# Writing out the step loops, turning the maxima first and sending their rows from the scalar engine's queue

## The chip, the cores and the metric

The kernel runs on one core of a Trainium2 chip. A core has a matrix engine (TensorE, PE in the profile), VectorE (DVE), ScalarE (ACT), GpSimd (POOL) and SyncE (SP, which here only issues DMAs), and 16 DMA engines that all queues share. The metric is the device time of one execution in microseconds (us). Before the change it is 2195.72 us, the median of 3 runs (2191.9 to 2201.74).

## What is computed

A block of cross attention and a mixture-of-experts layer over 128 sequences of 128 tokens, width 256:

```python
x = x + xattn(layernorm(x), ctx, Wq, Wk, Wv, Wo)     # 16 heads of width 16, softmax over the 128 keys
x = x + ffn(layernorm(x), Wg, bg, W1, b1, W2, b2)    # 16 experts, each token goes to its best one

# xattn
scores = einsum('bhid,bhjd->bhij', q, k) * scale
attn = softmax(scores, axis=-1)
out = einsum('bhij,bhjd->bhid', attn, v) @ Wo
# ffn: capacity 1024 tokens an expert, hidden width 1024
h = relu(einsum('ecd,edh->ech', buf, W1) + b1)
y = einsum('ech,ehd->ecd', h, W2) + b2
```

## The kernel before, in words

There are two phases. The attention phase handles the 128 sequences in 32 groups of 4. The expert phase handles 16 experts in 32 halves of 512 slots. Every engine has a program of its own, and semaphores order them.

The attention phase is a software pipeline. `step(st)` is one turn of it, and within it work for several groups stands side by side: `st.has(0)` guards work for the group c itself, `st.has(-1)` for the group before, `st.has(1)` to `st.has(4)` for later ones. `steps()` runs c from -3 to 32. The turns c = 1 to 26 are 13 iterations of a hardware loop with two turns in its body; the others are written out. In the loop, waits are against register values, and `wait_apart` puts a nop behind such a wait. `halves()` does the same in the expert phase, with four halves in the body of a loop of six iterations.

A turn of TensorE has two parts. `between_scores` (lines 861 to 925) does everything that isn't a score: transposes of On (`turn_on`), values, transposes of x and of the context, the transposes of the maxima M (L917), projections, and queries and keys for group c+2. Then comes the stretch of scores: `scores_by_key` (L995, the transposed scores of group c, for the exponentials), `scores_by_query` (L1012, the scores of group c+1, for the row maxima that VectorE takes at L625) and `weigh_values` (L1026). TensorE works in order, so each of these waits for the one ahead of it.

The maxima take a path of their own. L625 fills M while group c is `c+1` of the turn before. In the next turn TensorE turns M into rows (L917, into the bank psA[0], whose last reader is VectorE's `add_residual` of the turn before, so it first waits for x1_done), ScalarE writes their high part (L503, `Mparts[:, 0]`), VectorE their low part (L672), and two DMAs of 16 KB carry them into two rows of the stack `Qs` (L342, semaphore mrows_loaded). The first `scores_by_key` of the turn waits for these.

The stacks `Qs` and `Ks` hold queries and keys, split in parts, with double buffers. In turn c, SP waits until parts of group c+1 are stored and the last `scores_by_key` of turn c-1 is done (s2_done, for the buffer), and then issues 13 DMAs for group c+1: 12 of 256 KB (L330, L332) and a mask row (L336). The first `scores_by_query` of turn c waits for all 13 (stack_loaded), and it stands right behind the first `scores_by_key`. SP's queue is: the 13 stack loads, the wait for Mparts and its 2 DMAs (L342), the wait for the dispatch of group c-2 and the load of xr (L348), the store of x1 (L352), the stores of parts (L362), and the loads of x and context for group c+4 (L369, L370).

Of the kernel before, what the change touches and what calls it, by code (L numbers as in the profile page):

```python
# [56 lines left out]
class Step:  # L57


    def __init__(self, c, j=None):  # L60
        self.c, self.j = c, j

    def has(self, d, n=NG):

        return self.j is not None or 0 <= self.c + d < n

    def n(self, per, d, k=0):

        const = per * (self.c + d) + k
        return const if self.j is None else self.j * (2 * per) + const  # L70

    def half(self, per, d, k=0):

        const = per * ((self.c + d) // 2) + k
        return const if self.j is None else self.j * per + const
# [3 lines left out]


def wait_apart(eng, sem, value):


    eng.wait_ge(sem, value)
    if not isinstance(value, int):
        eng.nop(nofuse=True)
# [10 lines left out]
class Chain:  # L97
# [3 lines left out]
    def __init__(self, eng, sem, per_loop=0):  # L101
        self.eng, self.sem, self.n, self.per_loop, self.j = eng, sem, 0, per_loop, None
# [6 lines left out]
    def wait(self, n, apart=False):  # L109
        value = n if self.j is None else self.j * self.per_loop + n  # L110
        if apart:
            wait_apart(self.eng, self.sem, value)
        else:
            self.eng.wait_ge(self.sem, value)

    def link(self, ins, apart=False):
        self.wait(self.mark(ins), apart)

    def enter(self, j):
        self.j, self.n0 = j, self.n  # L120

    def leave(self, times):
        assert self.n - self.n0 == self.per_loop, (self.n - self.n0, self.per_loop)
        self.j, self.n = None, self.n0 + times * self.per_loop


def steps(eng, do, chain=None, first=-3, loop=(1, 13), last=NG):

    start, times = loop
    for c in range(first, start):  # L130
        do(Step(c))
    with eng.Fori(0, times) as j:
        if chain:
            chain.enter(j)
        do(Step(start, j))
        do(Step(start + 1, j))
        if chain:
            chain.leave(times)
    for c in range(start + 2 * times, last + 1):
        do(Step(c))  # L140


def attention_phase(nc, io, dr, sem, both):

    with ExitStack() as ctx:
# [147 lines left out]
        def _(sp):  # L293
# [10 lines left out]
            wait_apart(sp, maskrow_ready, 1)  # L304
# [10 lines left out]
            wait_apart(sp, empty_ready, 1)  # L315
# [4 lines left out]
            def step(st):  # L320
                if st.has(1):
                    p = st.par(1)
                    if not st.has(0):
                        wait_apart(sp, maskrow_stored, 16)
                        wait_apart(sp, stack_ones, 2)
                    wait_apart(sp, parts_stored[p], st.half(64, 1, 64))
                    if st.has(-1):
                        wait_apart(sp, s2_done, st.n(4 * G, 0))
# [5 lines left out]
                    row = dr["maskrow"].rearrange("(g b) s -> g (b s)", b=G)[st.n(1, 1) if st.j is None else bass.ds(st.n(1, 1), 1)]  # L334
                    row = row.rearrange("(a t) -> a t", a=1) if st.j is None else row
                    sp.dma_start(Ks[p][KROWS:KROWS + 1, :, :],  # L336
                                 row.rearrange("a (h t) -> a h t", h=1).broadcast_to([1, H, T])).then_inc(stack_loaded[p], 16)
                if st.has(0):
                    p = st.par(0)
                    wait_apart(sp, mparts_ready, st.n(1, 0, 1))  # L340
                    for i in range(2):
                        sp.dma_start(Qs[p][KROWS + 1 + i:KROWS + 2 + i, :, :], Mparts[:, i, :]).then_inc(mrows_loaded[p], 16)  # L342
                if st.has(0):
                    p = st.par(0)
                    if st.has(-2):
                        wait_apart(sp, x1_stored[p], st.half(16, -2, 16))
                        wait_apart(sp, dispatched[p], st.half(16 * G, -2, 16 * G))
                    sp.dma_start(xr[p][:, :, 0:D], x2d[:, bass.ds(st.n(G, 0), G), :]).then_inc(xr_loaded[p], 16)  # L348
                if st.has(-1):
                    p = st.par(-1)  # L350
                    wait_apart(sp, x1_done, st.n(G, 0))
                    sp.dma_start(out_sb[:, bass.ds(st.n(G, -1), G), :], xr[p][:, :, 0:D]).then_inc(x1_stored[p], 16)  # L352
                for i in emptied.get(st.c, ()) if st.j is None else ():
                    empty_rows(i)
                if st.has(2):
                    p = st.par(2)
                    if st.has(0):
                        wait_apart(sp, stack_loaded[p], st.half(STACK_DMAS * 16, 0, STACK_DMAS * 16))
                    for i in range(2 * DC):
                        name, c = ("qparts", "kparts")[i // DC], i % DC  # L360
                        wait_apart(sp, low_ready, st.n(2 * DC, 2, i + 1))
                        sp.dma_start(dr[name][p, :, c * P:(c + 1) * P, :].rearrange("a r t -> r a t"),  # L362
                                     parts[i // DC][:, c, :, :]).then_inc(parts_stored[p], 16)
                if st.has(4) and (st.j is not None or st.c > -3):
                    p = st.par(4)
                    if st.has(2):
                        wait_apart(sp, xn_ready, st.n(1, 2, 1))
                        wait_apart(sp, cT_done, st.n(2, 2, 2))
# [3 lines left out]
                if st.c == NG - 2 and st.j is None:  # L372

                    wait_apart(sp, xn_ready, NG)
                    wait_apart(sp, low_ready, 2 * DC * NG)
# [4 lines left out]
            for p in range(2):  # L380
                wait_apart(sp, x1_stored[p], 16 * NG // 2)
                wait_apart(sp, dispatched[p], 16 * G * NG // 2)
# [6 lines left out]
        def _(pool):  # L389
# [9 lines left out]
            wait_apart(pool, pool_const, 7)  # L399
# [5 lines left out]
            wait_apart(pool, pool_const2, 2)  # L405
            ones_under_products(nc.gpsimd, Qs[1]).then_inc(pool_const2, 1)
            wait_apart(pool, pool_const2, 3)
            chain = Chain(pool, pool_chain, per_loop=6)

            def step(st):  # L410
                if st.has(-1):
                    p = st.par(-1)
                    wait_apart(pool, stats2, st.n(1, 0))
                    n = chain.mark(nc.gpsimd.tensor_scalar(var2[:], ag2[:, :, 1], EPS, None, ALU.add))
                    nc.gpsimd.tensor_copy(xr[p][:, :, D + 2], ag2[:, :, 0])
                    chain.wait(n, apart=True)
                    nc.gpsimd.tensor_tensor(xr[p][:, :, D + 3], var2[:], half_neg[:], ALU.pow).then_inc(rstd2_ready, 1)
                if st.has(2):
                    for i in range(2 * DC):
                        wait_apart(pool, middle_kept, st.n(2 * DC, 2, i + 1))  # L420
# [3 lines left out]
                if st.has(3):  # L424
                    wait_apart(pool, stats1, st.n(1, 4))
                    chain.link(nc.gpsimd.tensor_scalar(var1[:], ag1[:, :, 1], EPS, None, ALU.add), apart=True)
                    chain.link(nc.gpsimd.tensor_tensor(rstd1[:], var1[:], half_neg[:], ALU.pow), apart=True)
                if st.has(3) and not st.has(0):
                    pool.sem_inc(rstd1_ready, 1)
                elif st.has(3):  # L430
                    if st.has(2):
                        wait_apart(pool, xT_done, st.n(2, 3))
# [4 lines left out]
                if st.j is None and st.c == -3:  # L437
                    for p in range(2):
                        ones_under_products(nc.gpsimd, Ks[p]).then_inc(pool_const2, 1)
                        wait_apart(pool, pool_const2, 4 + p)  # L440
                    pool.sem_inc(stack_ones, 1)
                if st.has(-1):
                    p = st.par(-1)
                    wait_apart(pool, rows_emptied, 16 * EMPTYING)
                    wait_apart(pool, route_ready, st.n(1, 0))
# [6 lines left out]
            steps(pool, step, chain)  # L452

        @block.scalar
        def _(act):
# [34 lines left out]

            def step(st):
                if st.has(-1):
# [6 lines left out]
                if st.has(0):  # L499
                    act.wait_ge(mT_done, st.n(1, 0, 1))  # L500
                    if st.has(-1):
                        act.wait_ge(mrows_loaded[st.par(-1)], st.half(32, -1, 32))
                    nc.scalar.activation(Mparts[:, 0, :], psA[0][0:H, :], ACT.Copy, scale=-1.0).then_inc(m_high_kept, 1)  # L503
                if st.has(2):
                    high_of_x(st, 1)
                if st.has(1):
# [44 lines left out]
        def _(dve):  # L551
# [105 lines left out]
            def step(st):  # L657
                p1, p3 = st.par(-1), st.par(3)
                route = st.has(-1)

                if st.has(-1):
# [8 lines left out]
                if st.has(0):  # L670
                    dve.wait_ge(m_high_kept, st.n(1, 0, 1))
                    nc.vector.scalar_tensor_tensor(out=Mparts[:, 1, :], in0=psA[0][0:H, :], scalar=-1.0,  # L672
                                                   in1=Mparts[:, 0, :], op0=ALU.mult, op1=ALU.subtract).then_inc(mparts_ready, 1)
# [13 lines left out]
                if st.has(-1):  # L687
                    add_residual(st, -1, G - 1)
                    chain.wait(stats_of_x1(st, -1, G - 1), apart=True)
# [18 lines left out]
                if st.has(1):  # L708
                    if st.has(-1):
                        wait_apart(dve, exp_done, st.n(16, 0))  # L710
                    nc.vector.tensor_copy(group_scale[st.par(1)][:], exp_scale[:, bass.ds(st.n(G, 1), G)]).then_inc(scale_ready, 1)
                maxima(st, 0, 3)
                if st.has(3):
                    if st.has(2):
                        dve.wait_ge(xn_ready, st.n(1, 3))
                    chain.wait(all_stats, apart=True)
# [106 lines left out]
                if st.j is None and st.c == -3:  # L823
                    prepare_weights()
                if st.j is None and st.c == -2:
# [6 lines left out]
            chain.per_loop = 2 * (2 * G + G + 11)  # L832
            steps(dve, step, chain)

        @block.tensor
        def _(pe):
# [57 lines left out]
            def between_scores(st):  # L894


                if st.has(-1):
                    turn_on(st, -1, G - 2)
# [13 lines left out]
                if st.has(-1):  # L912
                    pe.wait_ge(x1_done, st.n(G, -1, 2))
                if st.has(0):
# [163 lines left out]
def expert_phase(nc, io, dr, sem, both):  # L1078
    with ExitStack() as ctx:  # L1079
# [42 lines left out]
        class Half(Step):  # L1122


            def n(self, per, d, k=0):
                const = per * (self.c + d) + k
                return const if self.j is None else self.j * (4 * per) + const

            def half(self, per, d, k=0):
                const = per * ((self.c + d) // 2) + k  # L1130
                return const if self.j is None else self.j * (2 * per) + const

# [271 lines left out]
```

## Time and profile before

| | |
|---|---|
| Median of 3 runs | 2195.72 us |
| The profiled execution | 2192.69 us, span 2190.9 us |
| Mean granted clock of TensorE | 0.935 of full speed |
| TensorE busy | 90% |
| VectorE, ScalarE, GpSimd busy | 64%, 53%, 30% |
| Attention phase, expert phase | 0 to about 1422 us, 1422 us to the end |

The profiled execution lasts 3.0 us less than the median. In the profile a timeline line gives start, duration, engine, source line, instruction, the tiles it writes and reads, how many such instructions are merged, and in brackets how long the engine sat idle before it and what released it. "issue" as a releaser means that nothing the profile shows was waited for. SPq lines are the issue of DMAs in SP's queue.

### The profile page before, as it was taken

Reading aid. Unit: us, or ns where it says so; the run is one execution under the profiler, and the core shown is the slowest. Engines: PE = TensorE matmul, PEld = TensorE weight load, DVE = VectorE, ACT = ScalarE, POOL = GpSimd, SP = SyncE. Lnnn points to the kernel's source line nnn. Section 1 sums busy time; section 2 is a strip of 40 time slices with the busy share of each in tenths; the row PEclk is TensorE's granted clock in tenths of the full one; section 3 lists DMA queues with packets and bytes.
Section 4 is the critical chain, followed back from the end, with each engine's and each line's share of the span. In section 5 each row is a group of like instructions: output and inputs, shape, how many; then the busy total and the mean of one; then the engine's idle time right before and its main releaser. Section 6 shows DMA issues by size and latency. Waiting matters only on the chain. (4 is left out here: it accounts for less than half of the span.)

```text
span 2190.9 us, 50340 instructions
## 1 busy us (share of the span) xinstructions
PE 1963.8 (90%) x17795; PEld 1651.8 (75%) x17795; DVE 1404.5 (64%) x3499; ACT 1151.8 (53%) x2049; POOL 649.1 (30%) x676
## 2 busy tenths in 40 slices
PE   4588998988998998999899897589999999999998
PEld 3466776776776776777777676478898998998997
DVE  6466776766776776777767665365666655666654
ACT  2254564555555555565555554355555545555543
POOL 3124334334334334334334331102112112112112
PEclk8699999999999999999899898689999999999999
DMA  9976756656656656656656644123322223322221
GB/s 268 254 211 192 192 153 190 192 147 181 180 175 185 190 160 185 192 160 189 194 150 189 195 132 137 41 81 100 120 78 94 84 79 101 106 79 93 82 80 35
DMA packets 205225, 320.12 MB, mean 146 GB/s; under 512 B 18502, under 2 KB 187071, under 8 KB 198928
## 3 DMA queue, kind: packets, MB, share of 16 engines
q1 hardware_dynamic: 192784, 286.32, 45.3%
q0 software_dynamic: 12288, 31.48, 4.6%
q8 instruction: 130, 2.13, 0.4%
q14 instruction: 23, 0.19, 0.0%
HBM read 201.04 MB, written 118.00 MB: 146 GB/s over the span
## 5 line engine op out<-in xcount | busy, mean ns | idle before, releaser
L625 DVE TENSOR_REDUCE M<-psS 128x4 f32<-128x512 f32 x512 | 349.4, 686 | 210.3 <-PE psS L1012 196.8
L539 ACT ACTIVATE PT<-psS,group_scale 128x512 f32<-128x512 f32 x512 | 343.4, 695 | 200.1 <-PE psS L995 197.3
L1192 POOL DMA_INDIRECT out_dram<-yo,ids x128 | 134.4, 1050 | 634.3 <-DVE yo L1310 603.5
L1227 ACT ACTIVATE hf<-psH,bias 128x512 f32<-128x512 f32 x256 | 176.2, 688 | 264.0 <-PE psH L94 227.7
L995 PE MATMUL psS<-Qs,Ks 99*128 99x128 bf16 x2048 | 215.9, 232 | 94.2 <-DMA Qs<-Mparts 85.1
L92 PE MATMUL psY<-w_high,h_high 128*128 128x256 f32 x1024 | 289.8, 283 | 0.0
L94 PE MATMUL psY<-w_low,h_high 128*128 128x256 f32 x1024 | 286.4, 280 | 0.0
L93 PE MATMUL psY<-w_high,h_low 128*128 128x256 f32 x1024 | 286.2, 279 | 0.0
L422 POOL TENSOR_TENSOR parts<-deep,parts 128x512 bf16<-128x512 f32 x128 | 147.9, 1157 | 442.6 <-ACT parts L468 442.6
L1252 DVE TENSOR_TENSOR h_low<-hf,h_high 128x512 fp32r<-128x512 f32 x256 | 177.5, 693 | 149.0 <-ACT h_high L1230 149.0
L995 PEld LDWEIGHTS psS<-Qs,Ks 99*128 99x128 bf16 x2048 | 149.8, 104 | 136.5 <-issue 78.4
L1012 PE MATMUL psS<-Ks,Qs 97*128 97x128 bf16 x2048 | 219.2, 234 | 11.7 <-DMA Ks<-maskrow_dram 9.1
L1026 PE MATMUL psAV<-PT,V 128*32 128x128 f32 x4096 | 211.3, 285 | 0.4 <-ACT OT L530 0.4
L92 PE MATMUL psH<-xeT_high,w_high 128*128 128x512 f32 x512 | 202.8, 396 | 1.4 <-DVE xeT_low L1252 1.4
L94 PE MATMUL psH<-xeT_low,w_high 128*128 128x512 f32 x512 | 202.5, 396 | 0.0
L93 PE MATMUL psH<-xeT_high,w_low 128*128 128x512 f32 x512 | 202.4, 395 | 0.0
L92 PEld LDWEIGHTS psY<-w_high,h_high 128*128 128x128 f32 x1024 | 192.4, 188 | 1.5
L93 PEld LDWEIGHTS psY<-w_high,h_low 128*128 128x128 f32 x1024 | 192.0, 188 | 1.5
L94 PEld LDWEIGHTS psY<-w_low,h_high 128*128 128x128 f32 x1024 | 193.0, 188 | 0.0
L447 POOL DMA_INDIRECT rows_dram<-xr,sloti x128 | 129.6, 1013 | 176.7 <-issue 109.8
L1012 PEld LDWEIGHTS psS<-Ks,Qs 97*128 97x128 bf16 x2048 | 145.0, 105 | 44.9 <-issue 25.2
L1230 ACT ACTIVATE h_high<-psH,bias 128x512 fp32r<-128x512 f32 x256 | 173.9, 679 | 0.0
(187 smaller groups left out, 4267.6 us busy)
## 6 DMA issues: line engine op xcount, KB each, us to landing
Qs<-qparts_dram SPq DMA_DIRECT2D x192, 256.0 KB
Ks<-kparts_dram SPq DMA_DIRECT2D x192, 256.0 KB
qparts_dram<-parts SPq DMA_DIRECT2D x64, 384.0 KB, 3.6
kparts_dram<-parts SPq DMA_DIRECT2D x64, 384.0 KB, 2.8
rows_dram<-empty_row SPq DMA_DIRECT2D x16, 1040.0 KB, 16.2
rows<-rows_dram SPq DMA_DIRECT2D x32, 520.0 KB, 3.7
wide<-in_x SPq DMA_DIRECT2D x32, 512.0 KB, 4.3
xr<-in_x SPq DMA_DIRECT2D x32, 512.0 KB, 4.3
```

Of the source, the lines that this page charges most:

```text
L92: nc.tensor.matmul(out, a[0], b[0], start=first, stop=False)
L93: nc.tensor.matmul(out, a[1], b[0], start=False, stop=False)
L94: return nc.tensor.matmul(out, a[0], b[1], start=False, stop=last)
L422: nc.gpsimd.tensor_tensor(part[:, c, 2, :], rest[i], part[:, c, 1, :], ALU.subtract).then_inc(low_ready, 1)
L539: nc.scalar.activation(PT[t % 2][:, 4 * k:4 * k + 4, :], psS2[k % 2][:], ACT.Exp, scale=group_scale[st.par(0)][:, t:t + 1]).then_inc(exp_d ...
L625: nc.vector.tensor_reduce(M[:, t, 4 * k:4 * k + 4], psS1[k % 2][:], AX_X, ALU.max).then_inc(max_done, 1)
L995: last = nc.tensor.matmul(psS2[k % 2][:, i, :], Ks[p][0:r, h, t * S:(t + 1) * S], Qs[p][0:r, h, t * S:(t + 1) * S], start=True, stop=True)
L1012: last = nc.tensor.matmul(psS1[k % 2][:, i, :], Qs[p][0:r, h, t * S:(t + 1) * S], Ks[p][0:r, h, t * S:(t + 1) * S], start=True, stop=True)
L1026: last = nc.tensor.matmul(psAV[32 * i:32 * i + 32, k, :], V[st.par(0)][:, t - 1, h * VW:h * VW + 32], PT[(t - 1) % 2][:, h, :], start=True ...
L1227: nc.scalar.activation(hf[m % 2][:], psH[m % 4][:], ACT.Relu, bias=bias[p][:, m:m + 1]).then_inc(hf_kept, 1)
L1230: nc.scalar.activation(h[0][:, m, :], psH[m % 4][:], ACT.Relu, bias=bias[p][:, m:m + 1]).then_inc(h_high_ready, 1)
L1252: return nc.vector.tensor_tensor(part, whole, high.bitcast(F32), ALU.subtract)
```

## The change

There are three edits.

1. All loops are gone. `steps()` and `halves()` write every turn out, all waits are against constants, and the nops of `wait_apart` vanish. The order of the work isn't touched by this.
2. In `between_scores` the wait for x1_done and the transposes of the maxima (L917) come first, ahead of `turn_on`. ScalarE's high part and VectorE's low part become the first operation of their turns as well.
3. The two DMAs of Mparts leave SP's queue. ScalarE issues them, behind `high_of_x(st, 1)` and ahead of `keep_values(st, 1)`.

The core of the diff:

```diff
-def steps(eng, do, chain=None, first=-3, loop=(1, 13), last=NG):
-    start, times = loop
-    for c in range(first, start):
-        do(Step(c))
-    with eng.Fori(0, times) as j:
...
-        do(Step(start, j))
-        do(Step(start + 1, j))
...
+def steps(eng, do, first=-3, last=NG):
+    for c in range(first, last + 1):
         do(Step(c))
```

```diff
@@ SP's step
-                if st.has(0):
-                    p = st.par(0)
-                    wait_apart(sp, mparts_ready, st.n(1, 0, 1))
-                    for i in range(2):
-                        sp.dma_start(Qs[p][KROWS + 1 + i:KROWS + 2 + i, :, :], Mparts[:, i, :]).then_inc(mrows_loaded[p], 16)
```

```diff
@@ ScalarE's step
+            def high_of_maxima(st):
+                act.wait_ge(mT_done, st.n(1, 0, 1))
+                if st.has(-1):
+                    act.wait_ge(mrows_loaded[st.par(-1)], st.half(32, -1, 32))
+                nc.scalar.activation(Mparts[:, 0, :], psA[0][0:H, :], ACT.Copy, scale=-1.0).then_inc(m_high_kept, 1)
+
+            def send_maxima(st):
+                p = st.par(0)
+                act.wait_ge(mparts_ready, st.n(1, 0, 1))
+                if st.has(-2):
+                    act.wait_ge(s2_done, st.n(4 * G, -1))
+                for i in range(2):
+                    act.dma_start(Qs[p][KROWS + 1 + i:KROWS + 2 + i, :, :], Mparts[:, i, :]).then_inc(mrows_loaded[p], 16)
+
             def step(st):
+                if st.has(0):
+                    high_of_maxima(st)
                 if st.has(-1):
                     on_turned_back(st, -1, G - 2)
...
+                if st.has(2):
+                    high_of_x(st, 1)
                 if st.has(0):
...
-                if st.has(2):
-                    high_of_x(st, 1)
+                    send_maxima(st)
```

```diff
@@ VectorE's step: the block with L672 moves from behind add_residual(st, -1, G - 2) to the front
+                if st.has(0):
+                    dve.wait_ge(m_high_kept, st.n(1, 0, 1))
+                    nc.vector.scalar_tensor_tensor(out=Mparts[:, 1, :], in0=psA[0][0:H, :], scalar=-1.0,
+                                                   in1=Mparts[:, 0, :], op0=ALU.mult, op1=ALU.subtract).then_inc(mparts_ready, 1)
```

```diff
@@ TensorE's between_scores
                 if st.has(-1):
+                    pe.wait_ge(x1_done, st.n(G, -1, 2))
+                if st.has(0):
+                    pe.wait_ge(max_done, st.n(16, 1))
+                    for b in range(G):
+                        last = nc.tensor.transpose(psA[0][0:H, b * P:(b + 1) * P], M[:, b, :], ident[:])
+                    last.then_inc(mT_done, 1)
+                if st.has(-1):
                     turn_on(st, -1, G - 2)
...
-                if st.has(-1):
-                    pe.wait_ge(x1_done, st.n(G, -1, 2))
-                if st.has(0):
-                    pe.wait_ge(max_done, st.n(16, 1))
-                    for b in range(G):
-                        last = nc.tensor.transpose(psA[0][0:H, b * P:(b + 1) * P], M[:, b, :], ident[:])
-                    last.then_inc(mT_done, 1)
```

## Rows read from the trace of the kernel before

**Rows 1.** Windows by stage: width, busy us (count) of five engines, clock, DMA share, GB/s

```profile
134.40:1199.60 1065.20, 955.44 (x10437) 767.46 (x10435) 748.22 (x2115) 588.26 (x1132) 416.35 (x439) 0.93 0.62 177
...
1422.20:2190.90 768.70, 751.54 (x4865) 679.60 (x4865) 449.28 (x833) 419.04 (x640) 134.39 (x128) 0.99 0.26 87
```

**Rows 2.** Waits of PE from 134 to 1420: total us, times, longest

```profile
PE psS L995 <- DMA Qs<-Mparts: 76.8, 20, 8.4
PE psO L861 <- issue: 40.7, 10, 4.7
```

**Rows 3.** Timeline of PE: turns' starts (L861) and first scores (L995) in the loop

```profile
712.00 0.43 PE L861 MATMUL psO<-ident,On 128*128 128x128 f32 x2 [3.97 <-issue]
725.35 0.40 PE L995 MATMUL psS<-Qs,Ks 99*128 99x128 bf16 x4
763.75 0.61 PE L995 MATMUL psS<-Qs,Ks 99*128 99x128 bf16 x4 [2.68 <-DMA Qs<-Mparts]
...
805.08 0.61 PE L995 MATMUL psS<-Qs,Ks 99*128 99x128 bf16 x4 [3.42 <-DMA Qs<-Mparts]
```

**Rows 4.** Timeline of PE: first scores, early and late in the loop, then written out

```profile
186.69 0.60 PE L995 MATMUL psS<-Qs,Ks 99*128 99x128 bf16 x4 [3.24 <-DMA Qs<-Mparts]
1174.12 0.60 PE L995 MATMUL psS<-Qs,Ks 99*128 99x128 bf16 x4 [3.34 <-DMA Qs<-Mparts]
1214.91 0.61 PE L995 MATMUL psS<-Qs,Ks 99*128 99x128 bf16 x4 [3.38 <-DMA Qs<-Mparts]
1338.59 0.61 PE L995 MATMUL psS<-Qs,Ks 99*128 99x128 bf16 x4 [8.36 <-DMA Qs<-Mparts]
```

**Rows 5.** Timeline of SP's queue: first stack load, then the last ones

```profile
746.30 0.52 SPq L330 DMA_DIRECT2D Qs<-qparts_dram  x1
753.22 1.42 SPq L332 DMA_DIRECT2D Ks<-kparts_dram  x1
754.84 0.55 SPq L336 DMA_DIRECT2D Ks<-maskrow_dram  x1
755.49 1.17 SPq L342 DMA_DIRECT2D Qs<-Mparts  x2
762.45 0.38 SPq L348 DMA_DIRECT2D xr<-in_x  x1
...
786.77 0.52 SPq L330 DMA_DIRECT2D Qs<-qparts_dram  x1
```

**Rows 6.** Mparts' DMAs, issue to landing: turn at 755, turn at 719, last turn

```profile
DMA to landing us min/median/max: 7.1/7.3/7.6
...
DMA to landing us min/median/max: 2.5/2.7/2.9
...
DMA to landing us min/median/max: 2.1/2.1/2.2
```

**Rows 7.** Windows around the first scores at 763.75, and three for comparison

```profile
760.00:762.00 2.00, 1.07 (x5) 0.55 (x3) 1.14 (x5) 1.40 (x3) 1.65 (x4) 1.00 0.64 146
762.00:764.00 2.00, 0.25 (x3) 0.26 (x4) 0.41 (x1) 0.00 (x0) 0.90 (x1) 0.88 0.25 44
763.75:770.35 6.60, 6.60 (x37) 5.70 (x38) 4.31 (x8) 3.05 (x5) 1.15 (x1) 0.50 0.81 274
...
725.35:746.30 20.95, 20.34 (x281) 15.34 (x280) 17.01 (x48) 15.13 (x28) 11.64 (x11) 1.00 0.44 140
...
130.40:134.00 3.60, 3.60 (x24) 3.06 (x25) 3.40 (x9) 1.40 (x4) 0.00 (x0) 1.00 0.96 205
```

**Rows 8.** Timeline of PE, ACT and DVE around the head of a written-out turn

```profile
1240.53 0.44 PE L861 MATMUL psO<-ident,On 128*128 128x128 f32 x2
...
1240.28 0.42 DVE L608 TENSOR_TENSOR xr<-psA,xr 128x256 f32<-128x256 f32 x1 [0.57 <-PE psA L94]
...
1246.78 0.65 ACT L478 COPY V<-psS 128x256 f32<-128x256 f32 x2 [1.27 <-PE psS L94]
```

**Rows 9.** Timeline of PE: the shortest idle time in this phase's middle

```profile
130.40 0.63 PE L851 MATMUL psO<-ident,OT 128*128 128x128 f32 x4 [1.05 <-DVE xr L608]
```

More of the change, by code:

```diff
@@ L107, in mark, with wait, link @@
         return self.n
[L109 to L124, printed above, removed]
-def steps(eng, do, chain=None, first=-3, loop=(1, 13), last=NG):
-    start, times = loop
-    for c in range(first, start):
-        do(Step(c))
-    with eng.Fori(0, times) as j:
-        if chain:
-            chain.enter(j)
-        do(Step(start, j))
-        do(Step(start + 1, j))
-        if chain:
-            chain.leave(times)
-    for c in range(start + 2 * times, last + 1):
+    def wait(self, n):
+        self.eng.wait_ge(self.sem, n)
+    def link(self, ins):
+        self.wait(self.mark(ins))
+def steps(eng, do, first=-3, last=NG):
+    for c in range(first, last + 1):
         do(Step(c))
@@ L350, in step @@
                     p = st.par(-1)
-                    wait_apart(sp, x1_done, st.n(G, 0))
+                    sp.wait_ge(x1_done, st.n(G, 0))
                     sp.dma_start(out_sb[:, bass.ds(st.n(G, -1), G), :], xr[p][:, :, 0:D]).then_inc(x1_stored[p], 16)
-                for i in emptied.get(st.c, ()) if st.j is None else ():
+                for i in emptied.get(st.c, ()):
                     empty_rows(i)
@@ L436, in step @@
                     last.then_inc(xn_ready, 1)
-                if st.j is None and st.c == -3:
+                if st.c == -3:
                     for p in range(2):
                         ones_under_products(nc.gpsimd, Ks[p]).then_inc(pool_const2, 1)
-                        wait_apart(pool, pool_const2, 4 + p)
+                        pool.wait_ge(pool_const2, 4 + p)
                     pool.sem_inc(stack_ones, 1)
@@ L669, in step @@
                     add_residual(st, -1, G - 2)
[L670 to L673, printed above, removed]
                 if st.has(2):
@@ L688, in step @@
                     add_residual(st, -1, G - 1)
-                    chain.wait(stats_of_x1(st, -1, G - 1), apart=True)
+                    chain.wait(stats_of_x1(st, -1, G - 1))
                     for b in range(G):
@@ L715, in step @@
                         dve.wait_ge(xn_ready, st.n(1, 3))
-                    chain.wait(all_stats, apart=True)
+                    chain.wait(all_stats)
                     for b in range(G):
@@ L822, in step @@
                     last.then_inc(xn_ready, 1)
-                if st.j is None and st.c == -3:
+                if st.c == -3:
                     prepare_weights()
-                if st.j is None and st.c == -2:
+                if st.c == -2:
                     for p in range(2):
@@ L897, in between_scores @@
                 if st.has(-1):
+                    pe.wait_ge(x1_done, st.n(G, -1, 2))
+                if st.has(0):
+                    pe.wait_ge(max_done, st.n(16, 1))
[3 more added lines that the diff above has]
+                if st.has(-1):
                     turn_on(st, -1, G - 2)
@@ L1144, in halves @@
         def halves(eng, do, first=-1):
-            for c in range(first, 4):
-                do(Half(c))
-            with eng.Fori(0, NH // 4 - 2) as j:
-                for c in range(4):
-                    do(Half(4 + c, j))
-            for c in range(NH - 4, NH):
+            for c in range(first, NH):
                 do(Half(c))
@@ L1177, in do @@
                 if st.c % 2 == 1 and st.has(3, NH):
-                    wait_apart(sp, w_ready, st.expert(1, 3))
+                    sp.wait_ge(w_ready, st.expert(1, 3))
                     load_expert(st, 3)
```

117 lines of the change are left out of this document (49 added, 68 removed).

## The prediction

> **What bounds the kernel now.** I read the windows by stage first. In the expert phase TensorE is busy 751.5 of 768.7 us and the clock is full, so nothing the change does there can matter much. In the stretch of the looped turns of the attention phase it is busy 955.4 of 1065.2 us at a clock of 0.93 [rows 1]: the change has to earn its time there. Next come TensorE's waits in that phase. Two lines stand out: 76.8 us in 20 waits for the DMA of Mparts, and 40.7 us in 10 waits for nothing that the profile shows, at the first transpose of a turn (L861) [rows 2]. The second kind falls only on turns that begin an iteration of the loop (10 of the 12 returns): these are the loop's jumps back.
>
> The timeline then shows that the two kinds take turns. The turn with the jump sits idle 3.97 us at 712.00 and begins its scores at 725.35 with no wait. The next, with no jump, waits 2.68 us at 763.75. The one after it begins an iteration but has no idle time at its head, and it waits 3.42 us at 805.08 instead [rows 3]. So the jump's idle time is paid out of the wait for the rows. The period says the same: from 186.69 to 1174.12 there are 24 looped turns, 41.14 us each; from 1214.91 to 1338.59 there are 3 turns already written out, with no jump, 41.23 us each [rows 4]. Something other than TensorE sets the period.
>
> That is the stack. SP issues the first of its 13 loads at 746.30, when the last scores by key of the turn before are over, the last (the mask row) at 754.84, and the two of Mparts right behind, at 755.49 [rows 5]. In this turn Mparts lands 7.1 to 7.6 us after its issue, at 763.1 to 763.2, and the scores begin at 763.75. With the queue nearly empty the same DMAs land after 2.5 or 2.1 us [rows 6]. So they wait behind the stack's bytes, which the DMA share of 0.64 from 760 to 762 and 0.25 from 762 to 764 shows running out [rows 7]. The stack itself must land before the first scores by query, which stand directly behind. A turn is therefore the load, 746.30 to 763.75 (17.5 us; 18.3 us from 786.77 to 805.08), plus the scores, 763.75 to 786.77 (23.0 us) [rows 3, 5].
>
> **The change part by part.** *Writing out.* It removes the 40.7 us of idle time at the jumps [rows 2]. I cost it at nothing: what hides it is the stack load, and the three written-out turns are no shorter than the looped ones (41.23 against 41.14 us) [rows 4]. Without that cover it would be worth the 40.7 us. The register arithmetic and nops go too; SyncE issues a load each 0.6 us [rows 5] with or without them, so nothing again. The expert phase keeps its time, since TensorE is 98% busy there [rows 1]. The Trainium skill's page "Runtime: NRT & Kernel Launch", section "Instruction fetch mechanics", says that a taken branch breaks sequential prefetch and that kernels prefer full unrolling for it. The idle time at the jumps agrees with the first half; by the second the sum would gain 40.7 us more, and the 24 turns say otherwise.
>
> *Maxima first.* The transposes of M now wait for x1_done, the end of VectorE's L608. In a written-out turn this is 1240.28 + 0.42 = 1240.70, where `turn_on` began at 1240.53 [rows 8]. So TensorE starts 0.2 to 0.3 us later, and everything behind it in its queue does. VectorE now waits at the head of its turn for ScalarE's high part (L503); queued behind are the low part of On and the statistics of x. Both engines have idle time there, so I let the whole delay be 0.3 us; zero and 1 us are the bounds. What hides it is the wait for the stack.
>
> *Rows by ScalarE.* SP loses two issues of 0.6 us and a wait. Next in its queue is L348, which before started at 762.45, long after the 756.66 at which Mparts' issues were over, as it waits for the dispatch [rows 5]. So the stores and loads behind it move by nothing. ScalarE gains two issues: 1.2 us in all by L342, and at worst twice the 1.42 us of the slow issue at 753.22 [rows 5], 2.8 us. They stand where ScalarE sat idle 1.27 us ahead of L478 [rows 8]. That hides the 1.2 us; of the worst case 1.5 us would delay the values and what follows. This too lies under the wait for the stack.
>
> When do the rows land? They are ready earlier by what stood ahead of L917 (`turn_on`, half of the values, two sets of transposes), about 3 us by my estimate, and ScalarE sends them about when SP did or a little before. In a ring of their own they need between 2.1 us (quiet) and 7.6 us (behind the stack) [rows 6]. I take 3 to 5 us, nearer to the quiet rows, for no stack load is ahead of them in their queue. Then they land 2 us or more ahead of TensorE's need. The Trainium skill's "DMA: Bandwidth & Descriptors", section "Issuing engines are not separate DMA queues", speaks against it: DMAs issued by several engines run on the same 16 DMA engines and interleave, and only the issue is saved. By that the rows might land with the stack as before and this part would give nothing. The section "Queues, rings and completion order" has each DMA engine take turns between queues, which would give what I take. No row of this trace shows a small transfer of another queue beside the stack, so both stay.
>
> **What is late next** is the stack, and it lands at almost the same time: in its queue the mask row is 0.65 us ahead of Mparts in issue [rows 5]. So of the wait of 2.7 to 3.5 us only 0 to 0.65 us goes; I take 0.25. Besides, the first group of scores by key (0.40 us, to the next group, at the low clock, 0.23 at the full) is now done while TensorE waits for the stack and leaves the period: 0.4 us. The sum is 0.65 us a turn.
>
> *The clock.* Behind each such wait the granted clock is 0.50 from 763.75 to 770.35 [rows 7]. What it costs: the scores take 23.0 us in that turn and 20.95 us in the turn from 725.35 to 746.30, where it was full, so 2.05 us [rows 3, 5, 7]. The new idle time is the old 3.4 us, less 0.25, less 0.4 for the group, less 0.3 for the later start: 2.4 us. Idle times of 2.68 us and more lost the clock [rows 3], one of 1.05 us did not [rows 7, 9]. 2.4 lies nearer to the first, and idle times vary by half a us from turn to turn, so I let one turn in three keep its clock; none and all are the bounds.
>
> *Sum.* About 30 turns are of this kind (group 1 to group 30). 30 x 0.65 = 19.5 us, and 10 x 2.05 = 20.5 us: 40 us. The profiled execution would take 2192.7 - 40 = 2152.7 us. It lay 3.0 us below the median, so the median comes to 2155.7; I say 2155.
>
> **The rivals.**
> *The clock stays up nearly everywhere.* The idle time shrinks to below 2 us, because the stack lands sooner with less in its queue. Then 30 x 2.05 = 61.5 us and 19.5 us go: 2115. For it: the new idle time is below any that lost the clock in these rows. Against: the load took 18.3 us in the turn at 805, and then the idle time is long again.
> *The clock is lost everywhere.* Only 19.5 us or, with the landing's 0, 12 us go: 2176 to 2184.
> *The change doesn't do what it says.* The rows land with the stack on the other queue too. The wait keeps its length and only moves: 2190 to 2200.
> *Both kinds of idle time come out whole,* which needs the stack to be down when TensorE arrives: 76.8 + 40.7 = 117.5 us [rows 2], 2078. Against it: the DMA share runs out only after 760 [rows 7], and the first written-out turns wait 3.4 us with no jump [rows 4].
> *Slower: the code of all engines, fetched without end, stretches the stack load.* It shares the DMA engines. The place is the 13 issues, where a slow one costs 0.8 us over the usual 0.6 [rows 5]. Two such and their bytes a turn would be 1.6 us; less the 0.65 gained, 30 x 0.95 = 28 us: 2224. It decides from 0.65 us a turn on. For it: the written-out turns are 0.1 us longer than the looped ones. Against it: 0.1 is all.
>
> **How the numbers follow.** A measurement of this kernel can tell about 0.5% (11 us) from no change. The forecast, with the clock kept in some turns (2136 to 2172), has 0.47; clock kept nearly everywhere (2112 to 2136) 0.16; lost everywhere (2172 to 2184) 0.12; both idle times out whole 0.04; rows as late as before 0.14; slower by code 0.07. Faster by over 0.5% takes the first four, 0.79, within 0.5% 0.14, slower 0.07. The range 2112 to 2190 holds the first three and a part of the fifth, 0.8.
>
> **What would show it.** The idle time at L861 named "issue" is gone, and each turn's first scores by key run 2 us or more ahead of the first scores by query, which now have the wait, for the stack (the mask row), of 2 to 2.7 us. The turns take 39 to 40.5 us. The granted clock behind the waits is full in some turns, half in others. ScalarE's queue shows Mparts' DMAs with a landing of 3 to 5 us. It is wrong if the wait stays at L995, if a load takes over 18.5 us on average, or if a wait appears in TensorE's part between the scores.

## The result and the profile after

The changed kernel takes 2106.48 us, the median of 4 runs (2091.21 to 2114.24), against 2195.85 us before (4 runs). The ratio is 0.958, with a 95% interval of 0.952 to 0.964. That is 89 us less, where the prediction said 41 and its range ended at 2112. The direction was right; the size that was forecast is half of what came.

The profiled execution took 2114.24 us, the slowest of the four and 7.8 us above the median. Its windows by stage, in the columns of [rows 1]:

```profile
0.00:1343.40 1343.40, 1191.55 (x12930) 945.77 (x12930) 950.52 (x2666) 734.65 (x1409) 516.13 (x548) 0.93 0.67 189
1343.40:2112.10 768.70, 751.53 (x4865) 679.13 (x4865) 449.30 (x833) 419.59 (x640) 145.55 (x128) 0.99 0.27 87
```

The expert phase lasts 768.70 us, to the digit what it did [rows 1]. All of the difference of the two spans, 2190.9 - 2112.1 = 78.8 us, is in the attention phase, which ended at 1422.2 and now ends at 1343.4. TensorE's waits, which answer to [rows 2]:

```profile
PE psS L971 <- DMA Qs<-Mparts: 34.1, 29, 3.9
PE psS L988 <- DMA Ks<-maskrow_dram: 19.4, 20, 5.8
```

The idle time named "issue" at the head of the turns has gone. The wait of 76.8 us for the rows is now 34.1 us, and a second wait has appeared behind it, 19.4 us, for the mask row, the last load of the stack. The timeline of TensorE shows two turns, to be held against [rows 3]:

```profile
984.52 0.40 PE L971 MATMUL psS<-Qs,Ks 99*128 99x128 bf16 x4 [0.95 <-DMA Qs<-Mparts]
985.44 0.40 PE L988 MATMUL psS<-Ks,Qs 97*128 97x128 bf16 x4 [0.52 <-DMA Ks<-maskrow_dram]
...
1022.08 0.40 PE L971 MATMUL psS<-Qs,Ks 99*128 99x128 bf16 x4 [1.50 <-DMA Qs<-Mparts]
1022.60 0.61 PE L988 MATMUL psS<-Ks,Qs 97*128 97x128 bf16 x4
```

So one wait of 2.7 to 3.5 us has become two short ones with the first scores by key between them. The windows behind these two waits:

```profile
985.50:991.00 5.50, 5.29 (x62) 4.23 (x62) 5.13 (x14) 4.33 (x9) 1.16 (x1) 1.00 0.93 320
1022.60:1028.00 5.40, 5.40 (x29) 4.49 (x30) 3.87 (x7) 2.97 (x5) 1.16 (x1) 0.50 0.81 260
```

The first turn keeps the full clock (1.00, 2.4 GHz), the second falls to half (0.50, 1.2 GHz), and in about the same time the array does 62 matmuls in the one and 29 in the other.

The queues, to be held against [rows 5] (SPq is SP's, ACTq is ScalarE's):

```profile
968.17 0.50 SPq L299 DMA_DIRECT2D Qs<-qparts_dram  x1
...
976.43 0.67 SPq L305 DMA_DIRECT2D Ks<-maskrow_dram  x1
984.05 0.37 SPq L312 DMA_DIRECT2D xr<-in_x  x1
...
1005.17 0.50 SPq L299 DMA_DIRECT2D Qs<-qparts_dram  x1
```

```profile
975.65 1.16 ACTq L467 DMA_DIRECT2D Qs<-Mparts  x2
```

And the DMAs of Mparts over the whole run (64 of them), against [rows 6]:

```profile
L467 ACTq DMA_DIRECT2D Qs<-Mparts x64: 510/601/1137, 83.7 to 1283.5; - x64
...
DMA to landing us min/median/max: 2.1/7.9/9.3
```

On a queue of their own, with nothing ahead of them in it, the rows still need 7.9 us in the median. Over the whole run of the kernel before, the median is 8.1.

**One table for all that follows.** A turn is cut in two at three starts that every timeline shows: SP's first stack load, TensorE's first scores by query, SP's next first stack load. I call the parts "load" and "scores". For the turn above they are 985.44 - 968.17 = 17.27 us and 1005.17 - 985.44 = 19.73 us. The table has the means over 27 turns in a row, from the one whose load is issued between 162 and 169 us (group 3 of the count from 0). The median is that of all runs of a kernel, and the ratio is to runs of the kernel before made beside them. The turns are those of the one profiled execution, which is the slowest of its runs for the change, e4 and h2, and the fastest for e3, g3, h1, f2 and g4. The column "full" counts the turns whose scores took under 20.8 us; they are also those in which the granted clock stayed at 1.00 throughout the scores. Most of them take 19.7 to 20.0 us. In the kernel before, in g1 and in 12 of e4's 18 the full turns take 20.6 to 20.8; a wait of about 0.4 us for VectorE's xn is part of that.

| kernel | median us | ratio | load | scores | turn | full |
|---|---|---|---|---|---|---|
| before | 2195.9 | 1 | 19.36 | 21.75 | 41.11 | 10 |
| e1 written out | 2186.8 | 0.9955 | 18.73 | 22.24 | 40.97 | 0 |
| e2 written out, maxima first | 2185.8 | 0.9951 | 18.55 | 22.15 | 40.70 | 1 |
| e3 written out, sent by ScalarE | 2139.3 | 0.9749 | 17.67 | 21.62 | 39.29 | 6 |
| e4 maxima first, sent by ScalarE, loops | 2155.4 | 0.9808 | 19.27 | 20.79 | 40.06 | 18 |
| the change | 2106.5 | 0.9582 | 17.27 | 21.04 | 38.31 | 12 |
| g3 written out, filled | 2113.6 | 0.9632 | 18.37 | 19.83 | 38.20 | 27 |
| h1 written out, no rows sent | 2132.0 | 0.9716 | 17.18 | 21.89 | 39.07 | 0 |
| f1 the change, filled | 2078.5 | 0.9484 | 17.43 | 19.73 | 37.16 | 27 |
| f2 the change, sent early | 2081.9 | 0.9506 | 17.31 | 19.95 | 37.26 | 27 |
| h2 the change, sent behind the values | 2078.8 | 0.9465 | 17.46 | 20.03 | 37.49 | 23 |
| g2 as h2, filled | 2074.4 | 0.9455 | 17.24 | 19.84 | 37.08 | 27 |
| g1 as f2, a sixth of the stack left out | 2075.8 | 0.9461 | 16.61 | 20.57 | 37.18 | 27 |
| g4 as g2, mask row first | 2091.0 | 0.9529 | 17.80 | 19.73 | 37.53 | 27 |

### The profile page after: what moved, and what is told of

It is laid out like the page before. It is cut to its first block and busy times, and to the rows that moved or that the text cites. A ratio compares the mean times of both kernels' runs of the same rounds, so it can differ in the third digit from the quotient of the medians.

```text
span 2112.1 us, 44781 instructions
## 1 busy us (share of the span) xinstructions
PE 1943.1 (92%) x17795; PEld 1624.9 (77%) x17795; DVE 1399.8 (66%) x3499; ACT 1154.2 (55%) x2049; POOL 661.7 (31%) x676
## 5 line engine op out<-in xcount | busy, mean ns | idle before, releaser
L1154 POOL DMA_INDIRECT out_dram<-yo,ids x128 | 145.6, 1137 | 623.1 <-DVE yo L1272 592.4
L988 PEld LDWEIGHTS psS<-Ks,Qs 97*128 97x128 bf16 x2048 | 140.2, 103 | 76.7 <-DMA Ks<-maskrow_dram 40.7
```

Of the source, the lines that this page charges most:

```text
L988: last = nc.tensor.matmul(psS1[k % 2][:, i, :], Qs[p][0:r, h, t * S:(t + 1) * S], Ks[p][0:r, h, t * S:(t + 1) * S], start=True, stop=True)
```

## The experiments

### Which edit did it: four of the combinations

The theory (A) was that the stack's load sets the turn and hides the jumps, and that sending the rows from a queue of their own is what counts.

`e1_written_out` keeps the first edit alone. Against the change (the high part's place at the head of ScalarE's turn goes back, and VectorE's and TensorE's parts, at L640 and L878, likewise):

```diff
-                if st.has(0):
-                    high_of_maxima(st)
...
+                    sp.wait_ge(mparts_ready, st.n(1, 0, 1))
+                    for i in range(2):
+                        sp.dma_start(Qs[p][KROWS + 1 + i:KROWS + 2 + i, :, :], Mparts[:, i, :]).then_inc(mrows_loaded[p], 16)
```

> Only the loops are written out; the order and SP's queue are those of before. Theory A (the wait for the rows and the stack absorbs the idle time at the jumps): 2188 to 2204 us, as before, with a wait of 3 to 4 us ahead of the first scores by key in every turn and turns of 41 us. Rival (the jumps' 40.7 us come out whole): about 2155 us.

Measured: 2186.75 us (2182.84 to 2188.34), ratio 0.9955 (0.9937 to 0.9973). Its waits:

```profile
PE psS L974 <- DMA Qs<-Mparts: 114.3, 30, 8.3
```

The 40.7 us at the jumps are gone and the wait for the rows has grown from 76.8 to 114.3 us, by 37.5. That is theory A, though the time came out 1 us under its range. The 8 us that are left over are real: the interval ends at 0.9973 and does not reach 1. The table shows how it balances: the load part falls by 0.63 us, and the scores part rises by 0.49, because the turns behind a jump had the full clock in their scores (10 of 27 before, none now).

`e2_out_first` adds the second edit, the rows still in SP's queue.

> Written out, maxima turned first, but their rows still issued by SP behind the stack. Theory A (the rows stand behind the stack's bytes in SP's ring whenever they are ready): 2185 to 2204 us, the landing of Mparts within 0.5 us of that before. Rival (being ready 3 us earlier is what helped): near 2106 us.

Measured: 2185.79 us, ratio 0.9951 (0.9924 to 0.9978): the same as e1 within the intervals. The rows stand behind the stack all the same: in the 27 turns they are issued 8.7 us after the stack's first load in both, and land at 18.1 us for e1's 18.3. The wait is shorter (90.4 us in 30), since TensorE arrives 0.6 us later, and that is worth no time.

`e3_out_scalar` has the first and the third edit, with the maxima turned at the old place.

> Written out, rows sent by ScalarE, but the maxima turned at their old place, so that the rows are ready about 3 us later. Theory A (a ring of its own takes the rows from behind the stack): 2100 to 2130 us. Rival (on their own ring the rows take 8 us whatever is ahead, so they need the early start): they land 1 to 2 us behind the stack, 2140 to 2190 us.

Measured: 2139.3 us (2134.84 to 2146.65), ratio 0.9749 (0.9724 to 0.9774).

```profile
PE psS L971 <- DMA Qs<-Mparts: 62.3, 30, 5.8
...
PE psS L988 <- DMA Ks<-maskrow_dram: 6.3, 7, 4.4
```

The time lies 9 us above theory A's range and just under the rival's (2140 to 2190); by the reason neither was right. The rows land late, but not behind the stack: the wait for the mask row is still there in 7 turns. So the new queue brings 47 us on top of e1 without the second edit, and the second edit brings 33 us on top of that, where behind SP's queue it brought 1. The 33 are uncertain by some 15 us, since the interval of the change itself is 13 us wide on either side.

`e4_loops_first_scalar` keeps the loops and makes the other two edits. One condition differs from the change: ScalarE sends the rows only when the scores by key of the turn before are over, where the change waits for those two turns back. It never holds the rows up: in the 27 turns they go out 7.5 us or more after that point.

```diff
+                wait_apart(act, mparts_ready, st.n(1, 0, 1))
+                if st.has(-1):
+                    wait_apart(act, s2_done, st.n(4 * G, 0))
```

> The loops of before are kept, the other two edits are made. If the shorter wait no longer covers the jumps (10 idle times of 4 us), this is slower than the full change by 20 to 40 us: 2126 to 2147 us. Rival (the stack still covers them, a jump's 4 us replacing the wait of 1.5 to 2.5 us and its low clock): 2100 to 2120 us.

Measured: 2155.35 us (2153.31 to 2160.0), ratio 0.9808 (0.9789 to 0.9827): 49 us above the full change, where I expected 20 to 40 and the rival none.

```profile
PE psA L910 <- issue: 53.2, 12, 5.4
PE psS L1003 <- DMA Qs<-Mparts: 18.8, 16, 3.9
PE psS L1020 <- DMA Ks<-maskrow_dram: 17.2, 15, 7.0
```

With the wait for the rows shortened, it no longer hides the jumps (53.2 us in 12 turns). Writing out is worth 8 us alone and 49 us beside the other two edits, the latter again to within some 14 us.

### What the clock is worth

Theory B: a good part of the gain is the clock. `g3_out_filled` is e1 with idle transposes in TensorE's long wait, and nothing else. They add work and take none away.

```diff
+            def fill(st, n):
+                if st.has(-1) and st.has(0):
+                    for i in range(n):
+                        nc.tensor.transpose(psAV[:, i % G, :], ident[:], ident[:])
...
+                    if k == 0:
+                        fill(st, 26)
                     scores_by_key(st, 0, k)
```

> The kernel that is only written out, with 26 idle transposes (2.9 us) in TensorE's wait of 3.8 us ahead of the first scores by key, and nothing else. Theory B (the clock lost in these waits costs 2.0 to 2.5 us a turn): the clock stays full, scores of 19.8 to 20.3 us in place of 22.2, 2115 to 2130 us. Rival (the clock is worth the 2.05 us only where VectorE and ScalarE are behind as well): 2150 to 2187 us.

Measured: 2113.64 us (2109.1 to 2114.33), ratio 0.9632 (0.9608 to 0.9655). A turn of it in TensorE's timeline, and the window behind it:

```profile
942.92 3.00 PE L1013 MATMUL psAV<-ident 128*128 128x128 f32 x26
946.66 0.40 PE L974 MATMUL psS<-Qs,Ks 99*128 99x128 bf16 x4 [0.74 <-DMA Qs<-Mparts]
```

```profile
947.00:953.00 6.00, 5.87 (x73) 4.34 (x69) 5.68 (x15) 5.38 (x10) 1.30 (x1) 1.00 0.64 226
```

The clock stays full in all 27 turns, and the scores fall from 22.24 to 19.83 us, by 2.4 us a turn. The load part falls by 0.36 us too. Together that is 73 us less than e1, from 806 transposes whose result nobody reads; the change is 80 us below e1. The time is 1 us under the range I gave, the scores are within it.

`f1_filled` does the same to the full change, 8 transposes ahead of the first scores by key and 6 ahead of the first scores by query.

> The full change, with idle transposes put into TensorE's two waits: 8 ahead of the first scores by key, 6 between them and the first scores by query (0.11 us each, into the bank psAV that nothing reads before it is written again). They leave the work out of nothing and add 1.5 us of matmuls where TensorE waits. Theory B (a good part of the gain is the granted clock: turns that lose it have scores of 22.7 us, those that keep it 19.8 us): the clock stays full in nearly all turns, 2060 to 2080 us. Rival (the clock is a bystander, the load of the stack sets the turn): 2100 to 2125 us.

Measured: 2078.49 us (2075.05 to 2080.28), ratio 0.9484 (0.9466 to 0.9502). Again all 27 turns are full, and the scores fall from 21.04 to 19.73 us. Theory B holds in both. Of the change's own turns, 12 have the full clock.

### What the rows did in SP's queue

`h1_no_rows` is e1 without the rows: SP neither waits for Mparts nor sends it, and counts the semaphore up itself. The two rows keep their first value, so the scores by key are not the reference's.

```diff
-                    sp.wait_ge(mparts_ready, st.n(1, 0, 1))
-                    for i in range(2):
-                        sp.dma_start(Qs[p][KROWS + 1 + i:KROWS + 2 + i, :, :], Mparts[:, i, :]).then_inc(mrows_loaded[p], 16)
+                    sp.sem_inc(mrows_loaded[st.par(0)], 32)
```

> The kernel that is only written out, with the two DMAs of Mparts left out of SP's queue and SP's wait for them too (the rows keep their first value, so the exponentials are not the reference's). Theory E (the rows in SP's ring are what made the stack's load 17.9 us and what put the scores 0.8 us behind its landing): load 17.2 to 17.4 us, first scores by query at the landing, clock full in most turns, 2070 to 2095 us. Rival (the load got shorter for another reason): load stays 17.8 to 18.0 us, 2095 to 2115 us.

Measured: 2131.99 us (2128.45 to 2134.58), ratio 0.9716 (0.9681 to 0.9752). The load part is what theory E said, 17.18 us for e1's 18.73: taking the rows out of SP's queue gives 1.55 us a turn, and the change's 17.27 is the same within 0.1. The DMA packets in the traces show how much of this is the stack itself. Its last 16 KB packet ends 17.03 us after the first load's issue in e1, 16.47 in the change and 16.32 in h1 (means of the 27 turns; 16.91 in e2, 16.66 in e3). So of the change's 1.46 us some 0.56 are the stack landing earlier, 0.40 are the first scores by key, which now run inside the wait, and the remaining 0.5, by my estimate, are by how much the rows had landed behind the stack. What makes the stack land earlier is open. The time is not what it said, because the clock was lost. TensorE's timeline, the window behind it, and its wait in this phase:

```profile
1038.21 0.40 PE L971 MATMUL psS<-Qs,Ks 99*128 99x128 bf16 x4
1040.97 0.61 PE L988 MATMUL psS<-Ks,Qs 97*128 97x128 bf16 x4 [2.36 <-DMA Ks<-maskrow_dram]
```

```profile
1041.00:1046.00 5.00, 5.00 (x28) 4.09 (x29) 2.67 (x6) 1.58 (x3) 0.32 (x1) 0.50 0.76 263
```

```profile
PE psS L988 <- DMA Ks<-maskrow_dram: 72.1, 30, 7.1
```

Here TensorE waits for no rows, the first scores by key run as soon as it arrives, and then it waits in one piece: 72.1 us in 30 turns, and 1.58 to 2.63 us, 2.12 in the mean, in the 27 turns of the table. No turn is full. In the change the rows land about 0.9 us ahead of the first scores by query, the first scores by key fall into the middle of the wait, and both pieces together are 0.86 to 2.32 us, 1.48 in the mean. They are shorter because TensorE arrives later: 15.40 us after the stack's first load, 14.66 in h1, which has the maxima at their old place. The change is 26 us faster than the kernel that sends no rows at all.

Does it help that the wait is in two pieces? The traces don't show that it does. Between 1.2 and 1.7 us of wait in all, the change has 6 full turns and 9 with the clock lost. Waits of that length in one piece, in f2 and h2 below, kept the clock in 8 turns and lost it in 4. What separates h1 from the change as far as can be seen is the length.

### When the rows land

`f2_sent_early` moves ScalarE's two DMAs ahead of `keep_values(st, 0)`.

> The full change, with ScalarE sending the rows ahead of the values (keep_values 0), about 2.2 us earlier. Theory C (from ScalarE's queue the rows need about 8 us while the stack loads, counted from their issue): they land 2 us earlier, ahead of TensorE, the wait at the scores by key goes, 2085 to 2105 us. Rival (they land when the stack does, whenever issued): 2100 to 2120 us, wait unchanged.

Measured: 2081.9 us (2079.83 to 2085.69), ratio 0.9506 (0.9485 to 0.9527). The time is 3 us under theory C's range. The landing is what it said:

```profile
L467 ACTq DMA_DIRECT2D Qs<-Mparts x64: 510/601/878, 79.1 to 1251.9; - x64
...
DMA to landing us min/median/max: 2.1/7.8/10.0
```

The median from issue to landing is 7.8 us, as in the change, and the rows therefore land earlier by what they are issued earlier. The wait for them is gone in all turns but one, a wait for the stack of 22.4 us in 28 is left, and all 27 turns are full. TensorE's waits inside its part between the scores have grown, though. ScalarE's two issues now stand ahead of the values, which I take for the reason:

```profile
PE psO L827 <- DVE xr L585: 39.1, 30, 1.5
```

That line was 7.8 us in the change. TensorE arrives at the scores 16.36 us after the stack's first load for 15.40, and the load part is the same (17.31 for 17.27). So the later arrival costs nothing and shortens the wait ahead of the scores to 0.56 us a turn. Whether early rows would keep the clock without it no run shows.

`g2_after_values` sends them right behind `keep_values(st, 0)` and puts 6 idle transposes ahead of the first scores by query; `h2_after_values_bare` leaves the transposes out.

> The full change, with the rows sent right behind keep_values(0), where ScalarE has idle time, and 6 idle transposes ahead of the first scores by query. Rows land 1 us or more ahead of the stack, the clock stays full, and VectorE's additions are not late: 2065 to 2078 us. Rival (the stack sets the turn in all these kernels alike): 2076 to 2084 us.

> As g2_after_values without its 6 idle transposes. If sending the rows at this place is enough to keep the clock (waits of TensorE of 1.1 us a turn): within 6 us of 2074. If the transposes were what kept it: 2085 to 2105 us with scores over 21 us in some turns.

Measured: g2 2074.38 us (2072.6 to 2076.81), ratio 0.9455 (0.943 to 0.9479), scores of 19.84 us, all turns full. It is the fastest version that computes the reference, and within its range. What I said of VectorE's additions was wrong: TensorE waits 31.1 us in 30 turns for them at L827, where f2 has 39.1 and the change 7.8. h2: 2078.81 us (2075.13 to 2089.49), ratio 0.9465 (0.9428 to 0.9501), 23 turns full in its slowest execution. Its wait for the stack, all in one piece:

```profile
PE psS L988 <- DMA Ks<-maskrow_dram: 33.4, 30, 3.7
```

The intervals of the two overlap. Most of the gain over the change comes with the place of the send; TensorE arrives at the scores at 16.1 us here too, and no run has the one without the other; with the transposes the runs lie closer together, within 4 us for 14.

### What sets the turn then

`g1_five_slots` is f2 with the sixth pair of parts left out of the stack's loads from group 3 on (2 of 12 large DMAs, so the scores are not the reference's).

> The kernel with the rows sent early, whose stack loads leave out the sixth pair of parts from group 3 on (2 of the 12 large DMAs, so its scores are not the reference's). Theory D (the load of the stack sets the turn, TensorE waits 1.2 us for it): the load takes 17.3 x 10/12 = 14.5 us, the turn falls only by the wait of 0.7 to 1.2 us until TensorE's own work sets it, 2045 to 2062 us, and the wait for the mask row vanishes. Rival (TensorE sets it already): 2078 to 2086 us.

Measured: 2075.82 us (2074.36 to 2079.52), ratio 0.9461 (0.9436 to 0.9487). The stack is waited for once in this whole phase, and the time falls by 6 us only (10 us by the ratios), not by the 20 to 37 expected. The turn falls by 0.08 us. That is just under the rival's range, and the rival (TensorE sets it already) is near the truth:

```profile
PE psO L830 <- DVE xr L588: 39.5, 30, 1.5
PE psA L934 <- DVE xn L632: 16.7, 30, 3.4
...
PE psS L991 <- DMA Ks<-maskrow_dram: 6.0, 1, 6.0
```

The load part falls from 17.31 to 16.61 us (16.51 to 16.71 in the 27 turns, now TensorE's own time) and the scores rise from 19.95 to 20.57, with a wait for VectorE's xn in 30 turns (16.7 us). In f2 the stack and TensorE's own chain were within 1 us of each other.

`g4_mask_first` is g2 with the mask row issued ahead of the 12 large loads.

> As g2_after_values, with SP issuing the mask row ahead of the 12 large loads instead of behind them. If the small row at the tail of the ring delays the stack's landing, the load falls by 0.3 to 0.6 us a turn: 9 to 18 us below g2_after_values. Rival (bytes alone count): within 4 us of it.

Measured: 2091.03 us (2087.37 to 2092.02), ratio 0.9529 (0.9506 to 0.9552): 17 us slower than g2, so neither range holds. From the first large load the load part is 17.26 us as in g2 (17.24), so the mask row's own issue ahead of it, 0.54 us a turn, comes on top. From that issue the load part is 17.80 us and the scores are 19.73 us: they got no longer. The turn is 0.45 us longer. The tail of the queue wasn't the delay.

## Why the prediction fell short

**What bounds the kernel: right.** The stack's load set the turn and paid for the jumps. e1 shows it: 40.7 us of idle time removed, 37.5 us of wait added, 8 us of time gained where I said nothing.

**The step that failed is "What is late next".** It let 0.25 us of the wait go, with 0 to 0.65 as bounds, and 0.4 us for the first scores by key: 0.65 us a turn. The load part fell by 1.46 us from e1 to the change, and by 1.55 in h1. The 0.4 was right. The rows had landed some 0.5 us behind the stack, by the estimate above, which is within my bounds. The term that the sum put at nothing is the landing of the stack itself: I set it where it was in the trace, and it moved 0.56 us ahead. Only the first rival had the stack land sooner "with less in its queue"; I gave it a chance of 0.16, and its sum too had no saving for it. By which mechanism the stack's load gets shorter is open.

**The clock: named rightly, priced too low twice.** I took 2.05 us for a lost clock from two turns [rows 3, 7]; g3 gives 2.4 us over 27 turns. The cheap turn of mine stood behind a jump and was not a clean sample: its scores hold a wait of 0.48 us for VectorE's xn. And I let one turn in three keep the clock. The change has 12 of 27 full and 7 more between 21 and 22 us: the scores fell by 1.20 us a turn from e1, for which I had 2.05 / 3 = 0.68. I had worked out an idle time of 2.4 us, and it is 1.48 in the mean, for the load is shorter than I said by 0.8 us and TensorE arrives 0.6 us later than in e1, not 0.3. h1, with 2.12 us in the mean, lost the clock in every turn. So at the idle time that I forecast, one turn in three was too many, and the idle time was wrong the other way.

Together: 1.46 + 1.20 = 2.66 us a turn from e1 to the change, for 1.33 predicted. Over the 27 turns this is 72 us, and the two profiled executions differ by 71 (2185.17 and 2114.24). The medians differ by 80, as the change's profiled execution was its slowest; with the 9 us of writing out (by the medians of this table) that makes the 89.

**When the rows land: wrong, and for this the rule was right.** I took 3 to 5 us, and it is 7.9 in the median. The Trainium skill's "DMA: Bandwidth & Descriptors", section "Issuing engines are not separate DMA queues", says that transfers of all issuing engines interleave on the same 16 DMA engines; this trace agrees, with 7.9 us beside the stack and 2.1 us in quiet. What it adds, that only the issue is saved, doesn't hold here: e1 and e3, which differ in the queue alone, differ by 47 us. From issue to landing the rows take 7.9 us for e1's 8.7, and the load part is 1.06 us shorter. The rows land 0.3 to 1.8 us ahead of the first scores by query now, 0.9 in the mean. By the signs that the prediction named, this part was wrong: the wait stayed in the main at the scores by key (34.1 of 53.5 us), and a small one appeared between the scores (7.8 us at L827).

**Maxima first: the cost was right, the worth was missed.** The start of the turn moved little (TensorE waits 7.8 us in 30 at L827 and 3.7 in 23 at L878). I gave the edit no worth of its own. It has 33 us beside the new queue and 1 without it. Beside the new queue the rows land 0.7 us earlier with it (16.40 us after the stack's first load, for 17.14 in e3), and the waits ahead of the scores fall from 2.02 to 1.48 us a turn.

**ScalarE's issues** cost 0.60 us each in the median, 0.58 by L342 before, and hid in its idle time at that place: TensorE's wait for x1 at the head of its turn (L827; L830 in e2) is 7.9 us in e2, where SP sends the rows, and 7.8 in the change. **The expert phase** was right to the digit. The rival of the clock kept nearly everywhere (2115) came nearest in time, and its reason was good: the stack landed sooner and the idle time shrank to below 2 us. But the clock was kept in 12 turns of 27 and not nearly everywhere, and its number had the same 0.65 us for the load; the two errors nearly cancel, which is luck. The rival in which all idle time comes out (2078) had no part in it: 53.5 us of waits are left. The slower rival had none either: the load didn't grow.

## What to carry to other kernels

Where a matrix engine waits at a regular place, price the clock behind the wait before the wait itself, from turns that differ in nothing else; a few idle matmuls in the wait measure it at once. Ask of a small transfer not only when it lands but what it does to the transfer in front of it, and take it out to see. An idle time that costs nothing today, like the jumps of a loop here, is a debt that falls due when its cover is made shorter: it was 8 us alone and about 49 us beside the other edits.

## What the runs showed of the hardware that I had not expected

- Waits of 1.6 to 2.6 us, once a turn, lost the clock in all 27 turns (h1). Waits of 0.9 to 2.3 us in all, mostly in two pieces, lost it in 15 (the change), and waits of 0.2 to 1.6 us in 4 (h2). There is no sharp edge: in h2 one turn kept the clock after 1.55 us and one lost it after 1.47. The scores take 19.8 us at the full clock and up to 22.7 us with it lost.
- Between runs of the changed kernel the time varies by 23 us (2091 to 2114), where the filled versions vary by 4 to 5 us. The mean granted clock of the four runs goes with it: 0.960 in the fastest, 0.948 in the slowest. Where waits are of a length that loses the clock in some turns and not in others, the median of a few runs is uncertain by as much as a small change is worth.
- A DMA of 16 KB on an otherwise empty queue takes 7.8 to 7.9 us beside a load of 3 MB on another queue, nearly four times its 2.1 us in quiet.
